# Causal attention: diagonal blocks packed into full score tiles, wider projection units, and masks on VectorE

**Trace summary.** The page is one execution under the profiler, slowest core; times in us unless marked ns, Lnnn a source line. Parts: engine busy times, 40 slices in busy tenths (PEclk is TensorE's granted clock), DMA queues, the critical chain, the costliest instruction groups (busy, mean ns, idle before and its releaser), DMA issues. The chain is left out here.

```text
span 1767.5 us, 33285 instructions
## 1 busy us (share of the span) xinstructions
PE 1657.9 (94%) x12079; PEld 886.8 (50%) x12079; DVE 785.6 (44%) x1893; ACT 1347.1 (76%) x1725; POOL 827.8 (47%) x835
## 2 busy tenths in 40 slices
PE   6679999999999999999999999999489999999998
PEld 5533334333333333434333333333278888888887
DVE  6742232333323333242421112111258787878787
ACT  3377888888888888888889999999356565656553
POOL 1553444554444454444543343333355656565552
PEclk9989999999999999999999999999699999999999
DMA  4986737447373664727547546430201112121201
GB/s 142 264 217 129 134 103 129 98 96 133 120 127 84 110 123 126 130 76 120 98 108 142 94 72 105 54 58 10 98 7 50 58 39 67 36 71 36 71 12 37
DMA packets 106965, 167.27 MB, mean 95 GB/s; under 512 B 11244, under 2 KB 72852, under 8 KB 98900
## 3 DMA queue, kind: packets, MB, share of 16 engines
q1 hardware_dynamic: 106836, 165.57, 42.9%
HBM read 98.41 MB, written 67.11 MB: 94 GB/s over the span
## 5 line engine op out<-in xcount | busy, mean ns | idle before, releaser
L810 ACT ACTIVATE b_probs<-bank 128x1024 f32<-128x1024 f32 (+3 forms) x1280 | 1034.3, 933 | 117.4 <-PE bank L679 113.4
L874 POOL TENSOR_TENSOR b_probs<-b_probs,b_tri 128x256 f32<-128x256 f32 x512 | 369.0, 735 | 595.5 <-ACT b_probs L810 595.3
L699 PE MATMUL bank<-b_probs,b_v 128*32 128x512 f32 (+3 forms) x5120 | 602.2, 542 | 1.1 <-POOL b_probs L874 1.1
L679 PE MATMUL bank<-b_q,b_k 48*128 48x512 f32 (+3 forms) x2560 | 481.4, 434 | 32.8 <-ACT b_probs L810 21.1
L679 PEld LDWEIGHTS bank<-b_q,b_k 48*128 48x128 f32 x2560 | 214.9, 184 | 454.9 <-ACT b_probs L810 275.4
L1541 POOL TENSOR_TENSOR c_hid<-c_hid 128x512 fp32r<-128x512 f32 x128 | 165.1, 1291 | 195.6 <-ACT c_hid L1488 195.5
L1683 DVE SCALAR_TENSOR_TENSOR c_acc<-bank,c_gates,c_acc 128x256 f32<-128x256 f32 x448 | 191.9, 475 | 67.6 <-PE bank L1396 67.6
L1485 ACT ACTIVATE c_hid<-bank,c_b 128x512 f32<-128x512 f32 x128 | 88.3, 690 | 170.3 <-PE bank L1385 169.6
L1385 PE MATMUL bank<-c_xnT,c_w 128*128 128x512 f32 x768 | 204.0, 402 | 7.9 <-DVE c_xnT L1583 7.9
L1396 PE MATMUL bank<-c_w,c_hid 128*128 128x256 f32 x1536 | 209.1, 285 | 0.0
L1396 PEld LDWEIGHTS bank<-c_w,c_hid 128*128 128x128 f32 x1536 | 195.2, 188 | 10.1 <-issue 3.1
(11 more groups left out here) (130 smaller groups left out, 1187.7 us busy)
## 6 DMA issues: line engine op xcount, KB each, us to landing
parts_dram<-a_parts SPq DMA_DIRECT2D x64, 512.0 KB, 5.2
b_q<-parts_dram SPq DMA_DIRECT2D x90, 256.0 KB, 8.8
b_k<-parts_dram SPq DMA_DIRECT2D x90, 256.0 KB, 18.8
v_dram<-a_v SPq DMA_DIRECT2D x64, 256.0 KB, 3.2
b_v<-v_dram SPq DMA_DIRECT2D x15, 1024.0 KB, 24.9
a_x<-x SPq DMA_DIRECT2D x16, 512.0 KB, 5.4
att_dram<-b_on SPq DMA_DIRECT2D x256, 32.0 KB, 1.7
c_att_sb<-att_dram SPq DMA_DIRECT2D x16, 512.0 KB, 4.5
```

The source lines that it names most:

```text
L679: mm = pe.matmul(scores_slot(m)[:, side, off:CH], k_sb[g % 2][of, m % PAIRS, kb * P:(kb + 1) * P], q_sb[g % 2][of, m % PAIRS, c * CH + off ...
L699: mm = pe.matmul(bank[2 * HD * j:2 * HD * (j + 1), 6 + half[g, c], off:CH], v_heads[g % 2][:, kb, j, :], probs[(2 * n + j // 2) % PB][:, j ...
L810: nc.scalar.activation(probs[m % PB][:, :, off:CH], scores_slot(m)[:, :, off:CH], ACT.Exp, scale=1.0 / HD).then_inc(probs_ready, 1)
L874: nc.gpsimd.tensor_tensor(probs[m % PB][:, :, off:off + P], probs[m % PB][:, :, off:off + P], tri_sb[:], ALU.mult).then_inc(probs_masked, 1)
```

**Starting point.**

| what | before |
|---|---|
| time, median of 3 (lowest to highest) | 1771.39 us (1768.68 to 1771.95) |
| the profiled execution: time, span | 1769.32 us, 1767.5 us |
| TensorE busy in the span | 1657.9 us (94%) |
| ScalarE busy | 1347.1 us (76%) |
| VectorE busy | 785.6 us (44%) |
| GpSimd busy | 827.8 us (47%) |
| instructions | 33285 |

**Task.**

```python
B, N, D, H, HD = 4, 2048, 256, 16, 16
def attention(x, Wq, Wk, Wv, Wo, bo):              # x is layer-normed
    q, k, v = (heads(x @ W.T) for W in (Wq, Wk, Wv))     # B, H, N, HD
    q, k = rope(q), rope(k)
    scores = einsum('bhqd,bhkd->bhqk', q, k) / HD + causal_mask
    out = einsum('bhqk,bhkd->bhqd', softmax(scores), v)
    return merge(out) @ Wo.T + bo
x = x + attention(layernorm(x), ...)
x = x + mixture_of_8_experts(layernorm(x), ...)          # top 2 of 8, not touched by the change
```

**Modification.** The blocks on a chunk's diagonal no longer have score tiles of their own width: the second (384 queries) and the fourth (128) of a chunk share one tile of 512 columns, and so do the third blocks (256) of two chunks, so that a group has 34 steps and every exp covers 128x1024. The matrix products keep their shapes. The masks move from GpSimd to VectorE, ahead of `normalise` and of the unit of the same step; where two masked blocks lie in a tile one instruction does both. A chunk's 14 units become 7: one with all 8 transposes, two each for Q and K with 512 columns in place of 256, and two for V with two token blocks each. The places of units, statistics, rotations, loads and stores in the sequence of steps are set anew.

```diff
--- before
+++ after
@@ the order of the steps @@
-STEPS = TT * NC * (NC + 1) // 2
...
+class Part:
+    def __init__(self, c, kb, at, off, width):
+        self.c, self.kb = c, kb
+        self.columns, self.queries = slice(at, at + width), slice(off, off + width)
+        self.tokens = slice(c * CH + off, c * CH + off + width)
+        self.keys = slice(kb * P, (kb + 1) * P)
+class Step:
+    def __init__(self, g, *parts):
+        self.g, self.parts = g, parts
+        self.masked = [p.columns.start // P for p in parts if p.kb >= p.c * TT]
 def step_order():
...
+    def full(c):
+        return [Step(g, Part(c, kb, 0, 0, CH)) for kb in range(c * TT)]
+    def first(c):
+        return Step(g, Part(c, c * TT, 0, 0, CH))
+    def second_and_fourth(c):
+        return Step(g, Part(c, c * TT + 1, 0, P, 3 * P), Part(c, c * TT + 3, 3 * P, 3 * P, P))
+    def third(*pair):
+        return Step(g, *(Part(c, c * TT + 2, 2 * P * i, 2 * P, 2 * P) for i, c in enumerate(pair)))
...
         if g == 0:
...
         else:
-            alternate(ending, full[1])
-        alternate(diagonal[1], full[2])
...
+            alternate(ending, full(1))
+            alternate([first(1), second_and_fourth(1), third(1, 2)], full(2))
+            alternate([first(2), second_and_fourth(2)], full(3)[:2])
+            alternate([first(0), third(0, 3), second_and_fourth(0)], full(3)[2:])
+        ending = [first(3), second_and_fourth(3)]
...
-TURN, Q, K, V = 0, 2, 6, 10
-UNITS = 14
-FIRST_UNITS_AT = (5, 7, 9, 12, 14, 17, 23, 25, 27, 29, 31, 33, 35, 38)
-UNITS_AT = (2, 4, 6, 9, 11, 13, 18, 20, 22, 24, 29, 31, 33, 37)
-FIRST_Q_ROTATED_AT, Q_ROTATED_AT, K_ROTATED_AT = 20, 16, 36
+TURN, Q, K, V = 0, 1, 3, 5
+UNITS = 7
+FIRST_UNITS_AT = (3, 7, 11, 15, 19, 23, 29)
+UNITS_AT = (3, 6, 10, 14, 17, 23, 29)
+Q_ROTATED_AT, K_ROTATED_AT = 12, 27
+STEPS = 34
+MISSING = 2
@@ TensorE: scores, outputs, units @@
-                for side in range(SIDES):
-                    of = slice(side * ROWS, side * ROWS + R * HD)
-                    mm = pe.matmul(scores_slot(m)[:, side, off:CH], k_sb[g % 2][of, m % PAIRS, kb * P:(kb + 1) * P],
-                                   q_sb[g % 2][of, m % PAIRS, c * CH + off:(c + 1) * CH], start=True, stop=True)
+                for part in parts:
+                    for side in range(SIDES):
+                        of = slice(side * ROWS, side * ROWS + R * HD)
+                        mm = pe.matmul(scores_slot(m)[:, side, part.columns], k_sb[g % 2][of, pair, part.keys],
+                                       q_sb[g % 2][of, pair, part.tokens], start=True, stop=True)
...
-                    mm = qk_column(to[:, 0:CH // 2], (kind - Q) // TT * KD + t, 0,
-                                   slice(half_chunk * CH // 2, (half_chunk + 1) * CH // 2))
+                    mm = qk_column(to[:, 0, :], kind - Q, 0)
...
-                    mm = v_rows(to[:, 0:D], kind - V, 0)
+                    for t in range(2):
+                        mm = v_rows(to[:, 0, t * D:(t + 1) * D], 2 * (kind - V) + t, 0)
@@ ScalarE: exp @@
-                off = first_column(c, kb)
-                nc.scalar.activation(probs[m % PB][:, :, off:CH], scores_slot(m)[:, :, off:CH], ACT.Exp,
-                                     scale=1.0 / HD).then_inc(probs_ready, 1)
+                nc.scalar.activation(probs[m % PB][:], scores_slot(m), ACT.Exp, scale=1.0 / HD).then_inc(probs_ready, 1)
@@ GpSimd: the masks go @@
-                if on_diagonal[n]:
-                    off = first_column(c, kb)
-                    for m in (2 * n, 2 * n + 1):
-                        pool.wait_ge(probs_ready, m + 1)
-                        nc.gpsimd.tensor_tensor(probs[m % PB][:, :, off:off + P], probs[m % PB][:, :, off:off + P],
-                                                tri_sb[:], ALU.mult).then_inc(probs_masked, 1)
@@ VectorE: units, masks @@
+                if kind == TURN:
+                    nc.vector.tensor_copy(xnT[0][0][:], of).then_inc(f_xnT_high, 1)
+                    dve.wait_ge(f_xnT_high, i + 1)
+                    nc.vector.tensor_tensor(xnT[0][1][:], of, xnT[0][0][:].bitcast(F32), ALU.subtract).then_inc(unit_read, 1)
...
+            def masks(n):
+                for m in (2 * n, 2 * n + 1):
+                    dve.wait_ge(probs_ready, m + 1)
+                    blocks = probs[m % PB][:].rearrange("p s (b q) -> p s b q", q=P)
+                    first, last = steps[n].masked[0], steps[n].masked[-1]
+                    of = blocks[:, :, first:last + 1:max(last - first, 1), :]
+                    nc.vector.tensor_tensor(of, of, tri_sb[:].unsqueeze(2).to_broadcast([P, 2, len(steps[n].masked), P]),
+                                            ALU.mult).then_inc(probs_masked, 1)
...
             for n in range(len(steps)):
+                if steps[n].masked:
+                    masks(n)
                 if n - 1 in finished_at:
                     normalise(finished_at[n - 1])
                 i, at = place(n)
                 if unit_beside(n):
                     unit(*unit_beside(n))
-                if at == 33 and i + 1 < LATER:
+                if at == 16 and i + 1 < LATER:
                     later_statistics(i + 1)
-                if at == 39 and i + 1 < LATER:
+                if at == 27 and i + 1 < LATER:
                     later_normed(i + 1)
```

More of the change, by code:

```diff
@@ L252, in root @@
         nc.gpsimd.tensor_tensor(self.cent_s[:], self.cent_n[:], self.cent_half[:], ALU.pow).then_inc(self.cent_rooted, 1)
-def step_order():
[L259 to L263, removed]
+class Part:
[4 more added lines that the diff above has]
+        self.keys = slice(kb * P, (kb + 1) * P)
@@ new lines, with alternate @@
+class Step:
+    def __init__(self, g, *parts):
+        self.g, self.parts = g, parts
+        self.masked = [p.columns.start // P for p in parts if p.kb >= p.c * TT]
+def step_order():
+    order = []
+    def full(c):
[6 more added lines that the diff above has]
+        return Step(g, *(Part(c, c * TT + 2, 2 * P * i, 2 * P, 2 * P) for i, c in enumerate(pair)))
+    def alternate(diagonal, blocks):
+        for i, block in enumerate(blocks):
+            order.extend(diagonal[i:i + 1])
+            order.append(block)
+    ending = []
@@ L265, in step_order @@
     for g in range(GROUPS):
-        full = [[(g, c, kb) for kb in range(c * TT)] for c in range(NC)]
-        diagonal = [[(g, c, c * TT + t) for t in range(TT)] for c in range(NC)]
         if g == 0:
-            alternate(full[1], diagonal[0])
-        else:
-            alternate(ending, full[1])
-        alternate(diagonal[1], full[2])
[L273 to L279, removed]
@@ L280, in step_order @@
-        ending = diagonal[3]
+            order.append(full(1)[0])
+            alternate([first(0), second_and_fourth(0), third(0, 1)], full(1)[1:])
+            alternate([first(1), second_and_fourth(1)], full(2))
+            alternate([first(2), second_and_fourth(2), third(2, 3)], full(3))
+        else:
+            alternate(ending, full(1))
+            alternate([first(1), second_and_fourth(1), third(1, 2)], full(2))
+            alternate([first(2), second_and_fourth(2)], full(3)[:2])
+            alternate([first(0), third(0, 3), second_and_fourth(0)], full(3)[2:])
@@ L301, in place @@
 def place(n):
-    return (n + TT) // STEPS, (n + TT) % STEPS
+    return (n + MISSING) // STEPS, (n + MISSING) % STEPS
 def ring_order(steps):
@@ L313, in ring_order @@
             i, kind = unit_beside(n)
-            entries.insert(RING_PLACE, (False, i * UNITS + kind))
+            entries.insert(1, (False, i * UNITS + kind))
         ring.extend(entry for entry in entries if not entry[0] or entry[1] < 2 * len(steps))
@@ L436, in attend @@
     first_of, last_of = {}, {}
-    for n, (g, c, kb) in enumerate(steps):
-        first_of.setdefault((g, c), n)
-        last_of[g, c] = n
+    for n, step in enumerate(steps):
+        for part in step.parts:
+            first_of.setdefault((step.g, part.c), n)
+            last_of[step.g, part.c] = n
     finished = sorted(last_of, key=last_of.get)
-    finished_at = {last_of[x]: z for z, x in enumerate(finished)}
+    finished_at = {last_of[chunk]: z for z, chunk in enumerate(finished)}
     group_end = [max(last_of[g, c] for c in range(NC)) for g in range(GROUPS)]
-    on_diagonal = [kb >= c * TT for _, c, kb in steps]
     masks_by = [0]
-    for diagonal in on_diagonal:
-        masks_by.append(masks_by[-1] + 2 * diagonal)
+    for step in steps:
+        masks_by.append(masks_by[-1] + 2 * bool(step.masked))
     half, freed_by = {}, {}
     holder = [None, None]
[L450 to L455, removed]
+    for n, step in enumerate(steps):
+        for part in step.parts:
+            chunk = step.g, part.c
+            if first_of[chunk] == n:
+                k = [y is None or last_of[y] < n for y in holder].index(True)
+                half[chunk] = k
+                freed_by[chunk] = 0 if holder[k] is None else finished.index(holder[k]) + 1
```

(140 more changed lines are left out.)

6 lines of the change are left out of this document (removed).

**Outcome.** The kernel now needs 2.6% more time.

The change makes the kernel slower: 1817.17 us median of 4 (1810.34 to 1820.62) against 1770.04 us, a ratio of 1.0263 with a 95% interval of 1.0242 to 1.0284. The profiled execution took 1815.02 us, its span is 1813.2 us.

A forecast was written before the change was run, and what follows sets the result against it. In the attention TensorE was taken to set the pace with units between the steps, ScalarE without them. The terms, -12 - 17 - 14 + 22 + 10, were summed to -11 us: 1760 us, between 1735 and 1784.

The forecast's parts named there:

- the transposes' unit behind the division at step 3: Groups with units: VectorE reads the slot only after `normalise`, so TensorE waits about 2.2 us in each of ten, 22 us.
- a mask behind the division at step 20: `normalise` at step 20 delays the mask of step 21 on VectorE by about 1 us, 10 us in all.
- strongest counter-case: Alternations give nothing; VectorE's masks and longer unit reads hold the ring at most units, another 15 us: 1785 us; slower 0.26.
- The two reads behind it: VectorE's reads of the transposes' slot, twice 1,024 columns, were put at about 2.5 us.
- The groups without units: ScalarE sets the pace; 12 fewer exps per group save 2.5 us each, about 12 us over five groups.
- Wider units: Q and K matmuls of 512 columns on TensorE save 1.6 us for each of 11 chunks, 17 us.
- fewer alternations of scores and outputs: Where TensorE sets the pace, six fewer per group may give 1.3 us each group, 14 us, a guess.

**Why the prediction was wrong.**

**The main cause.** The kernel became slower, 1817.2 us in place of 1770.0, because the next chunk's x comes too late for VectorE. The new sequence issues its load at step 6 behind thirteen transfers of the next group's Q, K and V (step 5), where before it stood ahead of them; it lands in 25.3 us in place of 5.4. And VectorE takes the statistics of that chunk at step 16 of 34, where before it did so at step 33 of 40. So VectorE stood idle for 88.2 us at ten statistics, and whatever comes behind them in its order, masks and the reading of units, held TensorE. Loading x ahead of those transfers (at step 3), and nothing else, takes the kernel from 1817.2 to 1749.0 us, below the 1769.6 of the kernel before, run beside it. No run kept the late load and moved the statistics back instead, so whether that alone would do as well stays open.

The Trainium skill, "DMA: Bandwidth & Descriptors", section "Queues, rings and completion order", says that SyncE's transfers have one ring on each DMA engine and that descriptors are taken in ring order. The trace agrees: the same 512 KB land in 25.3 us behind those transfers and in 6.0 us ahead of them.

**The step that failed.** The prediction listed what comes with the change as two places where VectorE's order makes TensorE wait: the transposes' unit behind the division at step 3 (22 us in all) and a mask behind the division at step 20 (10 us). It priced the places of units and masks and never those of the load of x and of the statistics, though the same diff moves both. That term was put at nothing without a reason, and it is 68 us by its removal. The prediction's strongest counter-case, longer unit reads and masks holding the ring at most units, named another mechanism; its sum was also off, since without the 14 us saved and with 15 us lost the terms come to 1789 us and not 1785.

**What was right.** The wait at the transposes' unit was put at 2.2 us per group; it is 1.96. (The two reads behind it were put at 2.5 us as twice a row's 0.69 for each; that would be 2.8, and they take 2.4.) The wait of the mask behind the division was put at 1 us; it is 0.6 to 1.6, but in part by luck: with GpSimd's rotation of K delayed past the masks it was 0.5 in the one group with units that waits for no x. The groups without units were to gain 12 us and gained 7.8; TensorE is busy there for 309.8 of the 311.3 us left, so it may be what holds them now, which no run tests.

**What was mis-sized.** Wider units were to save 17 us of TensorE's time and fewer alternations of scores and outputs 14, the latter called a guess: 31 us. In the kernel with x early, the transposes' unit a step later and K rotated later, which took 1706.9 us, TensorE is busy for 758.0 us in the eleven groups that have projection units between their steps, against 807.7 before: 49.7 us less. Of that the Q and K matmuls give 85.7 - 73.1 = 12.6 us, and V's 43.6 - 37.3 = 6.3, by these rows of it (TensorE, Q and K with 512 columns, V with 256). The score products of all widths give another 14.7 us (324.5 to 309.8); how much of that, and of the rest, is due to fewer alternations no run separates.

```profile
L640 PE MATMUL bank<-a_xnT,a_w 128*128 128x512 f32 x264 | 73.1, 412 | 0.0
L648 PE MATMUL bank<-a_w,a_xnT 128*128 128x256 f32 x264 | 37.3, 290 | 0.0
```

The saving was there; the kernel as changed lost more than it. With x early alone it took 1749.0 us, 11 us under the forecast of 1760; that this is near is partly luck, for the savings were larger than forecast and the slow matmuls told of next were not in the sum.

**A wait was priced at its own length only.** In the groups with units 54.6 us were lost after all. TensorE's idle time grew by 88.4 - 19.7 = 68.7 us. Its busy time was 793.6 us, where the same 5,846 instructions take 758.0 us with hardly any waits: another 35.6 us, at a mean granted clock of 0.93 in place of 0.99. Against this stand the 49.7 us saved: 68.7 + 35.6 - 49.7 = 54.6. So in this kernel every two microseconds of added waiting went with about one more in slow matmuls, and the prediction had no term for it.

**Savings that didn't add up.** With the late x in place, moving the transposes' unit gave 6.5 us, which is not clear of the noise, and delaying the K rotation 15; with x early, the two together gave 1749.0 - 1706.9 = 42 us. While the landing of x ends the longest wait of nearly every group, what is saved ahead of it is spent waiting for it: VectorE's wait for x rose from 88.2 to 104.7 us when the unit was moved.

**Masks on VectorE.** With the rotation where the change puts it, this move cost time: with x early the kernel took 1749.0 us with the masks on VectorE and 1726.4 with the same packed masks on GpSimd (where the root of the next chunk's variance also moved, from step 17 to 26). What the traces show behind it: GpSimd, with no masks to wait for, runs its rotation as soon as K is read, and meets VectorE's masks in SBUF, the memory that both read from; in the one group that has units and waits for no x, delaying that rotation alone brought 77.8 us to 72.8. How much of the 23 us is this and how much the clock's, the runs don't split. Nor is the place of the masks settled: with the rotation delayed and the transposes' unit a step later the masks on VectorE gave 1706.9 us, and no run has the masks on GpSimd with that unit moved.

**What to carry to other kernels.**

When a sequence of steps is laid anew, price each load by what stands ahead of it on its queue and by the step of its first reader, before pricing the instructions; an engine that works in program order turns one late transfer into waits at everything behind it. An engine whose loop lost its waits no longer keeps to its places in the sequence: the step numbers in its code mean nothing until something paces it. And remove the wait that ends last first, since here the others showed their worth only then.

**What the runs showed of the hardware.**

TensorE's clock fell to half after a short wait. In group 10 of the changed kernel TensorE waited 1.96 us for the slot of the transposes' unit; eight products that took 1.07 us shortly before took 1.93 us shortly after (start us, us; VectorE's reads between them):

```profile
902.11 1.07 PE L730 MATMUL bank<-b_probs,b_v 128*32 128x512 f32 x8
...
912.10 1.23 DVE L1035 TENSOR_TENSOR a_xnT<-bank,a_xnT 128x1024 fp32r<-128x1024 f32 x1
...
913.38 0.73 PE L708 MATMUL bank<-b_q,b_k 48*128 48x512 f32 x4 [1.96 <-DVE a_xnT L1035]
...
916.19 1.93 PE L730 MATMUL bank<-b_probs,b_v 128*32 128x512 f32 x8
```

The granted clock of a stretch ahead of that wait, and of one behind it (PEclk is the third figure from the right):

```profile
902.10:908.60 6.50, 6.50 (x58) 2.23 (x56) 1.81 (x3) 6.50 (x8) 0.00 (x0) 1.00 0.15 55
915.10:920.90 5.80, 5.80 (x19) 2.46 (x18) 0.72 (x2) 2.69 (x3) 0.00 (x0) 0.50 1.05 127
```

1.00 is 2.4 GHz and 0.50 is 1.2 GHz. The same wait did not do this each time. In the kernel with x loaded early TensorE waited in each of ten groups 1.96 us for that slot, and later 0.94 and 1.64 us for masks; the granted clock fell to 0.50 behind the first in six groups and behind the last in four. In its group 4 the clock held behind the wait of 1.96 us, which ended at 402.8, and fell behind that of 1.62 us, which ended at 440.9:

```profile
403.50:406.50 3.00, 3.00 (x22) 0.91 (x23) 0.85 (x2) 3.00 (x4) 0.00 (x0) 1.00 1.11 156
442.40:445.40 3.00, 3.00 (x15) 0.98 (x12) 0.00 (x0) 1.94 (x2) 0.00 (x0) 0.50 0.04 11
```

In the kernel that took 1706.9 us, ten waits of 0.94 us and ten of 0.45 us were followed by no fall.

VectorE instructions with both inputs in SBUF were held by GpSimd's rotation, which reads SBUF too: a 512-column mask took 0.69 us alone, and two of them 3.39 us beside a rotation; the multiplication of the division 0.42 and 1.42. GpSimd was held as well: the second instruction of that rotation took 1.73 us, where one took 1.28 with no mask beside it. VectorE's transposes from PSUM took 0.72 us beside the rotation and alone, and masks of 256 columns beside GpSimd's root, which reads four columns, 0.42 to 0.46 us, where alone they took about 0.42. The Trainium skill, "SBUF — State Buffer", section "Who interferes with whom", says that VectorE's second SBUF input goes through a read interface that GpSimd uses too, and that the one which comes later is blocked. The trace agrees: the first of those two masks began 0.13 us behind the rotation's first instruction and ended 0.55 us behind its end.
